# Attention FFN pipeline: context matmuls ahead of two score matmuls, transpose at the end of the step, node bias on VectorE

## The chip, the cores and the metric

One core of a Trainium2 chip runs the whole program. The metric is the device time of one execution in microseconds (us). Engines: PE (TensorE matmuls; PEld are its weight loads), DVE (VectorE), ACT (ScalarE), POOL (GpSimd), SP (its queue issues transfers only).

## The reference, cut to what matters

The program runs six layers over x of 8 x 256 tokens x 128 features: FFN block, attention, the same FFN block, expert block, mamba block, expert block. The change lies in the "FFN" block (it runs twice), which is in truth a graph of six small attention nodes:

```python
for c in range(6):                       # NUM_NOD
    q = ew[c, 0] * (nodes[in_q] @ We[eq] + be[eq])
    k = ew[c, 1] * (nodes[in_k] @ We[ek] + be[ek])
    v = ew[c, 2] * (nodes[in_v] @ We[ev] + be[ev])
    o = _mha(q, k, v, Wq[c], Wk[c], Wv[c], Wo[c])   # 8 heads of 16, softmax
    nodes[c] = act_w[c] * o + q
out = _layernorm(nodes[5], ln_g, ln_b)   # x = x + 0.5 * out
```

## The kernel before, in words

`ffn_phase` is called twice. An item is one node c of one batch b (256 tokens), so 48 items (`ITEMS`) per phase. All engines run the same loop over 55 steps; in step s the stages of seven different items are at work, each a fixed lag behind: `f` (item s, queries and keys), `a` (item s-2, scores for the row maximum), `m` (s-3, the negated maxima), `e` (s-4, transposed scores, exponentials, values), `u` (s-5, the last exponential and the context), `o` (s-6, normalisation and output projection), and from step 47 on `tail` (the last node's layer norm, for batches r = 0 to 7). Each engine executes its list in the order in which it is written; semaphores join them. The order on PE in one step before is

```
tail, scores_t(u,3), scores(a,0), scores_t(e,0), scores(a,1), queries(f), scores(a,2), scores_t(e,1),
scores(a,3), values(m,e), scores(a,4), scores_t(e,2), scores(a,5), output(o), scores(a,6), context(u), scores(a,7)
```

- `scores(a, j)` (L354, 8 per step, 2 bf16 matmuls each) writes `s_bank[j % 2]`; it waits for the `row_max` (DVE, L577) of two pieces before, which reads the same bank.
- `scores_t(e, i)` (L371, 4 per step, 4 bf16 matmuls each) writes `t_bank[i % 2]`; it waits for the `exponent` (ACT, L507) two pieces before. So `scores_t(e, 1)` waits for the exponential of `scores_t(u, 3)`, which stands at the head of the same step. `scores_t(e, 0)` also waits for the row of maxima that ACT sends to `stack` by DMA (L554) a step before.
- `queries` (L388) and `output` (L440, L442) share `mix_bank`; `values` (L403, L410) and `context` (L428, 16 matmuls of 32 columns) share `act_bank`.
- `by_token` (DVE, L585) transposes the context, `invert` (L590) takes the reciprocal of the sums, `normalize` (POOL, L703) multiplies, `by_dim` (DVE, L597) transposes back, then `output` runs and ACT adds the bias and writes the node (L561, between exponentials 1 and 2 of item e). POOL's list is `negate(m)` (L669 and on), `normalize(o)`, `split(f)`.
- DVE's list before: `center(r)` (tail steps only, L603 to L611, waits for `tail`), `by_token(o)`, `row_max` 0, `invert`, `row_max` 1 to 3, `by_dim(o)`, `row_max` 4 to 7, and in the last steps `add(r)` (L618 to L630).

Of the kernel before, what the change touches and what calls it, by code (L numbers as in the profile page):

```python
# [8 lines left out]
ALU = mybir.AluOpType  # L9
# [5 lines left out]
B, N = 8, 256  # L15
# [4 lines left out]
SLOT = 32  # L20
# [236 lines left out]
def ffn_phase(k, w, tag, following=None):  # L257

    nc, d = k.nc, k.d
    with ExitStack() as ctx:  # L260
# [82 lines left out]
        def _(pe):  # L343
# [68 lines left out]
                                                start=True, stop=True)  # L412
                    last.then_inc(s["v_ps"], 1)

            def context(u):

                e, m = (Item(x) if x < ITEMS else None for x in (u.n + 1, u.n + 2))
                pe.wait_ge(s["pt_sb"], u.n * 4 + 4)
                if e:
                    pe.wait_ge(s["v_sb"], e.n + 1)  # L420
                    if m:
                        pe.wait_ge(s["mrow_sb"], m.n + 1)
                elif u.n:
                    pe.wait_ge(s["ct_sb"], u.n)
                for g in range(NG):
                    for half in range(2):
                        for h in range(GROUP):
                            last = nc.tensor.matmul(act_bank[h * SLOT:(h + 1) * SLOT, g * N:(g + 1) * N],  # L428
                                                    v[:, u.two, half, h * NG + g, :],
                                                    pt[:, u.two, g, half, h, :], start=half == 0, stop=half == 1,  # L430
                                                    tile_position=(0, h * SLOT))
                last.then_inc(s["ctx_ps"], 1)

            def output(o):

# [21 lines left out]
            for step in steps:  # L457
                f, a, m = ffn_item(step, 0), ffn_item(step, SCORE_LAG), ffn_item(step, MAX_LAG)
                e, u, o = ffn_item(step, EXP_LAG), ffn_item(step, SUM_LAG), ffn_item(step, OUT_LAG)
                if f and step < EXP_LAG:  # L460
                    queries(f)
                if ending(step, TAIL_LAG) is not None:
                    tail(ending(step, TAIL_LAG))
                if u:
                    scores_t(u, 3)
                if a:
                    scores(a, 0)
                if e:
                    scores_t(e, 0)
                if a:  # L470
                    scores(a, 1)
                if f and step >= EXP_LAG:
                    queries(f)
                if a:
                    scores(a, 2)
                if e:
                    scores_t(e, 1)
                if a:
                    scores(a, 3)
                values(m, e, o)  # L480
                if a:
                    scores(a, 4)
                if e:
                    scores_t(e, 2)
                if a:
                    scores(a, 5)
                if o:
                    output(o)
                if a:
                    scores(a, 6)  # L490
                if u:
                    context(u)
                if a:
                    scores(a, 7)
                if step < 2:
                    for b in range(2 + 2 * step, 4 + 4 * step):
                        front.turn(pe, b)

        @block.scalar
        def _(act):  # L500
# [9 lines left out]
            front.evacuate(act, 0)  # L510
            for step in steps:
                f, m, e = ffn_item(step, 0), ffn_item(step, MAX_LAG), ffn_item(step, EXP_LAG)
                u, o = ffn_item(step, SUM_LAG), ffn_item(step, OUT_LAG)
                if u:
                    exponent(u, 3)
                if e:
# [39 lines left out]
                        .then_inc(s["m_in"], 16)  # L556
                if e:
                    exponent(e, 1)
                if o:
                    act.wait_ge(s["out_ps"], o.n + 1)  # L560
                    nc.scalar.activation(tokens(nodes[o.c + 1], o), mix_bank[:, 0:N], ACT.Identity, bias=w.bo[:, o.c:o.c + 1])\  # L561
                        .then_inc(s["node_sb"], 1)
                if e:
                    exponent(e, 2)
                if step < 2:
                    for pair in range(1 + step, 2 + 2 * step):
# [2 lines left out]
        def _(dve):  # L569
# [7 lines left out]
                nc.vector.tensor_reduce(mx[:, a.two, half, head:head + 2], s_bank[j % 2][:, :, :], AX.X, ALU.max)\  # L577
                    .then_inc(s["mx_sb"], 1)

            def by_token(o):  # L580

                dve.wait_ge(s["ctx_ps"], o.n + 1)
                if o.n:
                    dve.wait_ge(s["cn_sb"], o.n)
                nc.vector.transpose(ct[:, :, :, :].rearrange("p g j e -> p (g j e)"), act_bank[:, :]).then_inc(s["ct_sb"], 1)  # L585

            def invert(o):

                dve.wait_ge(s["ct_sb"], o.n + 1)
                nc.vector.reciprocal(rsum[:, :, :], ct[:, :, :, SUMROW]).then_inc(s["rsum_sb"], 1)  # L590

            def by_dim(o):
# [49 lines left out]
            for p in range(2):  # L642
                rows(p)
            for step in steps:
                a, o = ffn_item(step, SCORE_LAG), ffn_item(step, OUT_LAG)
                if ending(step, TAIL_LAG) is not None:
                    center(ending(step, TAIL_LAG))
                if o:
                    by_token(o)
                for j in range(8):  # L650
                    if a:
                        row_max(a, j)
                    if o and j == 0:
                        invert(o)
                    if o and j == 3:
                        by_dim(o)
                if a and a.n + 2 < STACKS:
                    rows(a.n + 2)
                for r in added.get(ending(step, TAIL_LAG), ()):
# [1437 lines left out]
```

## Time and profile before

| | |
|---|---|
| median of 3 runs | 2119.23 us (2117.08 to 2120.23) |
| the profiled execution | 2119.23 us, span 2117.4 us |
| PE busy | 1961.0 us (93%) |
| DVE busy | 1683.6 us (80%) |
| ACT busy | 1313.8 us (62%) |
| POOL busy | 1170.4 us (55%) |
| the two FFN phases | from about 30 to 477 us and about 810 to 1257 us |

Busy times are sums over the span. A matmul's end is modelled, so the rows' starts and not their lengths tell how dense PE is: the spacing of two starts is what one piece of work takes.

### The profile page before, as it was taken

To read this page: it belongs to the slowest core of one execution; us is meant where nothing else is said; L and a number is where in the kernel's file an instruction comes from. 1 tells how busy PE (TensorE), PEld (TensorE's weight loads), DVE (VectorE), ACT (ScalarE), POOL (GpSimd) and SP (SyncE) were. 2 spreads that over 40 slices of the span, in tenths; PEclk is the share of its full clock that TensorE was granted. 3 is DMA by queue.
4 is the path that set the end of the run, shared out by engine and by line. 5 is a ranking of instruction groups with operands and counts; after the bars stand their busy time and mean duration, and the time that the engine had idled before them with its cause. 6 is when DMAs were issued, how large, how long until landed. Compare 5 with 4: busy or idle time off the path is not lost. (4 is left out here: it accounts for less than half of the span.)

```text
span 2117.4 us, 39266 instructions
## 1 busy us (share of the span) xinstructions
PE 1961.0 (93%) x14044; PEld 1440.9 (68%) x14044; DVE 1683.6 (80%) x2822; ACT 1313.8 (62%) x2591; POOL 1170.4 (55%) x1605
## 2 busy tenths in 40 slices
PE   6999999968999995999999869799999999999978
PEld 5677776646888873677777636587787777877745
DVE  5877777766888875777777766599999999999974
ACT  1566666644777772766666543558577576685543
POOL 2666666615667765666667503264755646646323
PEclk9999999988999996999999979899999999999989
DMA  4666666620000003665666423000000000000000
GB/s 136 159 158 158 159 159 158 149 65 1 2 1 2 2 1 94 156 163 155 162 155 161 124 69 140 1 1 1 1 1 1 1 1 1 1 1 1 1 16 21
DMA packets 147745, 144.86 MB, mean 68 GB/s; under 512 B 14048, under 2 KB 106976, under 8 KB 146912
## 3 DMA queue, kind: packets, MB, share of 16 engines
q1 hardware_dynamic: 127968, 132.91, 23.2%
q10 hardware_dynamic: 19584, 9.44, 2.5%
q8 instruction: 113, 1.85, 0.4%
q14 instruction: 80, 0.66, 0.1%
HBM read 94.07 MB, written 38.80 MB: 63 GB/s over the span
## 5 line engine op out<-in xcount | busy, mean ns | idle before, releaser
L577 DVE TENSOR_REDUCE sb_f_mx<-ps_f_s 128x2 f32<-128x512 f32 x768 | 501.9, 677 | 189.4 <-PE ps_f_s L354 186.3
L507 ACT ACTIVATE sb_f_pt<-ps_f_t 128x1024 f32<-128x1024 f32 x384 | 383.4, 1023 | 164.6 <-PE ps_f_t L371 162.4
L1940 POOL TENSOR_TENSOR sb_mb_h<-sb_mb_h 128x512 f32<-128x512 f32 x128 | 165.0, 1311 | 303.4 <-DVE sb_mb_h L1823 302.3
L354 PE MATMUL ps_f_s<-sb_f_stack 96*128 96x256 bf16 x1536 | 302.2, 279 | 27.8 <-DMA sb_f_stack<-f_scr 13.9
L1818 DVE TENSOR_TENSOR_SCAN sb_mb_h<-sb_mb_da,sb_mb_h 128x1024 f32<-128x1024 f32 x128 | 304.3, 2416 | 2.7 <-ACT sb_mb_da L1678 2.7
L1489 PE MATMUL ps_mb_f<-sb_mb_fc,sb_mb_cw 128*128 128x256 f32 x1280 | 286.8, 381 | 6.7 <-ACT sb_mb_fc L1691 6.6
L1489 PEld LDWEIGHTS ps_mb_f<-sb_mb_fc,sb_mb_cw 128*128 128x128 f32 x1280 | 239.7, 190 | 41.4 <-ACT sb_mb_fc L1691 8.9
L371 PE MATMUL ps_f_t<-sb_f_stack 128*128 128x256 bf16 x1536 | 232.1, 273 | 9.0 <-DMA sb_f_stack<-sb_f_mrow 5.3
L1678 ACT ACTIVATE sb_mb_da<-sb_mb_dl,sb_mb_an 128x255 f32<-128x255 f32 x512 | 211.0, 495 | 31.2 <-DVE sb_mb_h L1818 30.6
L354 PEld LDWEIGHTS ps_f_s<-sb_f_stack 96*128 96x128 bf16 x1536 | 131.8, 99 | 129.1 <-issue 44.0
L428 PE MATMUL ps_f_a<-sb_f_pt,sb_f_v 128*32 128x256 f32 x3072 | 189.1, 387 | 0.0
L371 PEld LDWEIGHTS ps_f_t<-sb_f_stack 128*128 128x128 bf16 x1536 | 146.5, 97 | 37.4 <-DMA sb_f_stack<-sb_f_mrow 12.4
L1811 DVE TENSOR_TENSOR sb_mb_h<-ps_mb_b,sb_mb_dx 128x1024 f32<-128x1024 f32 x128 | 149.9, 1210 | 10.3 <-PE ps_mb_b L1524 10.3
L1823 DVE TENSOR_TENSOR sb_mb_h<-sb_mb_h,ps_mb_c 128x1024 f32<-128x1024 f32 x128 | 148.6, 1200 | 1.6 <-PE ps_mb_c L1524 1.6
L1002 POOL TENSOR_SCALAR sb_at_pr<-sb_at_pr,sb_at_rinv 128x256 f32<-128x256 f32 x128 | 116.1, 927 | 60.8 <-DVE sb_at_rinv L925 60.8
L669 POOL TENSOR_SCALAR sb_f_nmx<-sb_f_mx 128x16 f32<-128x16 f32 x96 | 36.5, 380 | 188.8 <-DVE sb_f_mx L577 188.8
L428 PEld LDWEIGHTS ps_f_a<-sb_f_pt,sb_f_v 128*32 128x32 f32 x3072 | 91.3, 111 | 72.6 <-issue 24.5
L1042 ACT ACTIVATE sb_at_pr<-ps_at_sc,sb_at_nmx 128x256 f32<-128x256 f32 x256 | 118.9, 492 | 5.9 <-DVE sb_at_nmx L919 3.4
L1943 POOL TENSOR_TENSOR sb_mb_h<-sb_mb_h 128x256 f32<-128x256 f32 x128 | 118.6, 948 | 0.0
L690 POOL TENSOR_TENSOR sb_f_r<-sb_f_qf,sb_f_parts 128x512 f32<-128x512 f32 x96 | 113.9, 1186 | 7.7
L695 POOL TENSOR_TENSOR sb_f_parts<-sb_f_r,sb_f_parts 128x512 bf16<-128x512 f32 x96 | 111.7, 1163 | 7.7
L1027 ACT ACTIVATE sb_at_pt<-ps_at_tp 128x512 f32<-128x512 f32 x128 | 69.9, 604 | 66.0 <-PE ps_at_tp L841 66.0
(248 smaller groups left out, 3998.2 us busy)
## 6 DMA issues: line engine op xcount, KB each, us to landing
f_scr<-sb_f_parts SPq DMA_DIRECT2D x96, 384.0 KB, 2.8
sb_f_stack<-f_scr SPq DMA_DIRECT2D x192, 192.0 KB, 3.1
sb_f_stack<-f_scr SPq DMA_DIRECT2D x192, 128.0 KB, 3.2
sb_f_stack<-f_scr SPq DMA_DIRECT2D x192, 64.0 KB, 3.3
sb_f_stack<-sb_f_mrow ACTq DMA_DIRECT2D x96, 96.0 KB
sb_mb_cw<-in_cw SPq DMA_DIRECT2D x1, 5120.0 KB, 19.8
sb_prep_wn<-in_wn SPq DMA_DIRECT2D x6, 512.0 KB, 7.3
sb_m_w<-in_w SPq DMA_DIRECT2D x6, 256.0 KB, 3.3
```

Of the source, the lines that this page charges most:

```text
L354: last = nc.tensor.matmul(s_bank[j % 2][:, h, :], stack[0:ROWS, a.n % STACKS, 0, g * GROUP + pair * 2 + h, half * P:(half + 1) * P], stack ...
L371: last = nc.tensor.matmul(t_bank[i % 2][:, h, :], stack[:, e.n % STACKS, 1, g * GROUP + h, half * P:(half + 1) * P], stack[:, e.n % STACKS ...
L428: last = nc.tensor.matmul(act_bank[h * SLOT:(h + 1) * SLOT, g * N:(g + 1) * N], v[:, u.two, half, h * NG + g, :], pt[:, u.two, g, half, h, ...
L507: nc.scalar.activation(pt[:, e.two, g, half, :, :], t_bank[i % 2][:, :, :], ACT.Exp).then_inc(s["pt_sb"], 1)
L577: nc.vector.tensor_reduce(mx[:, a.two, half, head:head + 2], s_bank[j % 2][:, :, :], AX.X, ALU.max)\
L1042: last = nc.scalar.activation(pr[:, m.two, i, :], sc[h][:, i % 2, :], ACT.Exp, scale=scale, bias=nmx[:, m.two, i:i + 1], accum_out=rsum[:, ...
L1489: last = nc.tensor.matmul(f_bank[(1 + oc // 2) % 2][:, (oc % 2) * N:(oc % 2 + 1) * N], cw[:, ic, tap, oc * P:(oc + 1) * P], fc[:, ic, tap: ...
L1678: last = nc.scalar.activation(da[:, un % 2, c, i, 1:N], dl[:, m.parity, r, c, 1:N], ACT.Exp, scale=an[:, r, c, n:n + 1])
L1811: nc.vector.tensor_tensor(hb[:, c, :, :], b_bank[:, :, :], dx[:, m.parity, r, c:c + 1, :].broadcast_to([P, SG, N]), ALU.mult)\
L1818: nc.vector.tensor_tensor_scan(flat, da[:, un % 2, c, :, :].rearrange("p i n -> p (i n)"), flat, 0.0, ALU.mult, ALU.add).then_inc(s["scan_ ...
L1823: nc.vector.tensor_tensor(hb[:, c, :, :], hb[:, c, :, :], c_bank[:, :, :], ALU.mult).then_inc(s["hc_sb"], 1)
L1940: nc.gpsimd.tensor_tensor(hb[:, c, 0:2, :], hb[:, c, 0:2, :], hb[:, c, 2:4, :], ALU.add).then_inc(s["half_sb"], 1)
```

## The change

On PE, `scores_t(e, 1)` moves ahead of `queries(f)`, `scores_t(e, 2)` ahead of `scores(a, 3)`, `output(o)` ahead of `scores(a, 5)`, and `context(u)` ahead of `scores(a, 6)`. The context is now two calls, one for each half g, with nothing between them. On DVE, `by_token` runs for item u at the end of the step in which its context is computed (it ran at the head of the next step), with the reciprocal straight behind it; `by_dim(o)` comes after `row_max` 1 instead of 3. The bias of the node moves from ACT to DVE, behind `row_max` 4. The order on PE after is

```
tail, scores_t(u,3), scores(a,0), scores_t(e,0), scores(a,1), scores_t(e,1), queries(f), scores(a,2), scores_t(e,2),
scores(a,3), values(m,e), scores(a,4), output(o), scores(a,5), context(u,0), context(u,1), scores(a,6), scores(a,7)
```

```diff
--- before.py
+++ after.py
@@ -412,24 +412,25 @@
                                                 start=True, stop=True)
                     last.then_inc(s["v_ps"], 1)
 
-            def context(u):
+            def context(u, g):
 
                 e, m = (Item(x) if x < ITEMS else None for x in (u.n + 1, u.n + 2))
-                pe.wait_ge(s["pt_sb"], u.n * 4 + 4)
-                if e:
-                    pe.wait_ge(s["v_sb"], e.n + 1)
-                    if m:
-                        pe.wait_ge(s["mrow_sb"], m.n + 1)
-                elif u.n:
-                    pe.wait_ge(s["ct_sb"], u.n)
-                for g in range(NG):
-                    for half in range(2):
-                        for h in range(GROUP):
-                            last = nc.tensor.matmul(act_bank[h * SLOT:(h + 1) * SLOT, g * N:(g + 1) * N],
-                                                    v[:, u.two, half, h * NG + g, :],
-                                                    pt[:, u.two, g, half, h, :], start=half == 0, stop=half == 1,
-                                                    tile_position=(0, h * SLOT))
-                last.then_inc(s["ctx_ps"], 1)
+                if g == 0:
+                    pe.wait_ge(s["pt_sb"], u.n * 4 + 4)
+                    if e:
+                        pe.wait_ge(s["v_sb"], e.n + 1)
+                        if m:
+                            pe.wait_ge(s["mrow_sb"], m.n + 1)
+                    elif u.n:
+                        pe.wait_ge(s["ct_sb"], u.n)
+                for half in range(2):
+                    for h in range(GROUP):
+                        last = nc.tensor.matmul(act_bank[h * SLOT:(h + 1) * SLOT, g * N:(g + 1) * N],
+                                                v[:, u.two, half, h * NG + g, :],
+                                                pt[:, u.two, g, half, h, :], start=half == 0, stop=half == 1,
+                                                tile_position=(0, h * SLOT))
+                if g == NG - 1:
+                    last.then_inc(s["ctx_ps"], 1)
 
             def output(o):
 
@@ -469,28 +470,28 @@
                     scores_t(e, 0)
                 if a:
                     scores(a, 1)
+                if e:
+                    scores_t(e, 1)
                 if f and step >= EXP_LAG:
                     queries(f)
                 if a:
                     scores(a, 2)
                 if e:
-                    scores_t(e, 1)
+                    scores_t(e, 2)
                 if a:
                     scores(a, 3)
                 values(m, e, o)
                 if a:
                     scores(a, 4)
-                if e:
-                    scores_t(e, 2)
-                if a:
-                    scores(a, 5)
                 if o:
                     output(o)
                 if a:
+                    scores(a, 5)
+                if u:
+                    context(u, 0)
+                    context(u, 1)
+                if a:
                     scores(a, 6)
-                if u:
-                    context(u)
-                if a:
                     scores(a, 7)
                 if step < 2:
                     for b in range(2 + 2 * step, 4 + 4 * step):
@@ -510,7 +511,7 @@
             front.evacuate(act, 0)
             for step in steps:
                 f, m, e = ffn_item(step, 0), ffn_item(step, MAX_LAG), ffn_item(step, EXP_LAG)
-                u, o = ffn_item(step, SUM_LAG), ffn_item(step, OUT_LAG)
+                u = ffn_item(step, SUM_LAG)
                 if u:
                     exponent(u, 3)
                 if e:
@@ -556,11 +557,6 @@
                         .then_inc(s["m_in"], 16)
                 if e:
                     exponent(e, 1)
-                if o:
-                    act.wait_ge(s["out_ps"], o.n + 1)
-                    nc.scalar.activation(tokens(nodes[o.c + 1], o), mix_bank[:, 0:N], ACT.Identity, bias=w.bo[:, o.c:o.c + 1])\
-                        .then_inc(s["node_sb"], 1)
-                if e:
                     exponent(e, 2)
                 if step < 2:
                     for pair in range(1 + step, 2 + 2 * step):
@@ -577,16 +573,13 @@
                 nc.vector.tensor_reduce(mx[:, a.two, half, head:head + 2], s_bank[j % 2][:, :, :], AX.X, ALU.max)\
                     .then_inc(s["mx_sb"], 1)
 
-            def by_token(o):
-
-                dve.wait_ge(s["ctx_ps"], o.n + 1)
-                if o.n:
-                    dve.wait_ge(s["cn_sb"], o.n)
+            def by_token(u):
+
+                dve.wait_ge(s["ctx_ps"], u.n + 1)
+                if u.n:
+                    dve.wait_ge(s["cn_sb"], u.n)
                 nc.vector.transpose(ct[:, :, :, :].rearrange("p g j e -> p (g j e)"), act_bank[:, :]).then_inc(s["ct_sb"], 1)
-
-            def invert(o):
-
-                dve.wait_ge(s["ct_sb"], o.n + 1)
+                dve.wait_ge(s["ct_sb"], u.n + 1)
                 nc.vector.reciprocal(rsum[:, :, :], ct[:, :, :, SUMROW]).then_inc(s["rsum_sb"], 1)
 
             def by_dim(o):
@@ -642,18 +635,20 @@
             for p in range(2):
                 rows(p)
             for step in steps:
-                a, o = ffn_item(step, SCORE_LAG), ffn_item(step, OUT_LAG)
+                a, u, o = ffn_item(step, SCORE_LAG), ffn_item(step, SUM_LAG), ffn_item(step, OUT_LAG)
                 if ending(step, TAIL_LAG) is not None:
                     center(ending(step, TAIL_LAG))
-                if o:
-                    by_token(o)
                 for j in range(8):
                     if a:
                         row_max(a, j)
-                    if o and j == 0:
-                        invert(o)
-                    if o and j == 3:
+                    if o and j == 1:
                         by_dim(o)
+                    if o and j == 4:
+                        dve.wait_ge(s["out_ps"], o.n + 1)
+                        nc.vector.tensor_scalar(tokens(nodes[o.c + 1], o), mix_bank[:, 0:N], w.bo[:, o.c:o.c + 1], None,
+                                                ALU.add).then_inc(s["node_sb"], 1)
+                if u:
+                    by_token(u)
                 if a and a.n + 2 < STACKS:
                     rows(a.n + 2)
                 for r in added.get(ending(step, TAIL_LAG), ()):
```

## Rows read from the trace of the kernel before

**Rows 1.** Busy time by window (columns: PE, PEld, DVE, ACT, POOL, PE clock, DMA).
```profile
200.00:250.00 50.00, 50.00 (x479) 35.17 (x479) 38.51 (x70) 35.00 (x57) 32.23 (x63) 1.00 0.64 157
400.00:450.00 50.00, 41.76 (x409) 27.31 (x410) 35.43 (x88) 30.07 (x45) 18.65 (x42) 1.00 0.37 87
```

**Rows 2.** Timeline of DVE: by_token of steps 6, 46, 6, 46 of the two phases.
```profile
76.75 0.71 DVE L585 STREAM_TRANSPOSE sb_f_ct<-ps_f_a 128x512 f32<-128x512 f32 x1
...
402.83 0.70 DVE L585 STREAM_TRANSPOSE sb_f_ct<-ps_f_a 128x512 f32<-128x512 f32 x1
...
857.51 0.70 DVE L585 STREAM_TRANSPOSE sb_f_ct<-ps_f_a 128x512 f32<-128x512 f32 x1
...
1183.42 0.71 DVE L585 STREAM_TRANSPOSE sb_f_ct<-ps_f_a 128x512 f32<-128x512 f32 x1
```

**Rows 3.** Timeline of PE, one step of the first phase (start, length).
```profile
205.92 0.39 PE L354 MATMUL ps_f_s<-sb_f_stack 96*128 96x256 bf16 x2
206.15 0.60 PE L371 MATMUL ps_f_t<-sb_f_stack 128*128 128x256 bf16 x4
...
207.47 0.60 PE L388 MATMUL ps_f_d<-sb_f_node,sb_ffn_wq 128*128 128x256 f32 x2
...
212.14 1.93 PE L428 MATMUL ps_f_a<-sb_f_pt,sb_f_v 128*32 128x256 f32 x32
214.01 0.39 PE L354 MATMUL ps_f_s<-sb_f_stack 96*128 96x256 bf16 x2
```

**Rows 4.** Timeline of ACT and its queue, the same step.
```profile
206.78 1.94 ACT L507 ACTIVATE sb_f_pt<-ps_f_t 128x1024 f32<-128x1024 f32 x2 [1.00 <-PE ps_f_t L371]
...
210.74 0.79 ACTq L554 DMA_DIRECT2D sb_f_stack<-sb_f_mrow  x1
...
212.49 0.47 ACT L561 ACTIVATE sb_f_node<-ps_f_d,sb_ffn_bo 128x256 f32<-128x256 f32 x1
```

**Rows 5.** Timeline, step 50: an exponential and the weight load that waits for it.
```profile
442.01 1.94 ACT L507 ACTIVATE sb_f_pt<-ps_f_t 128x1024 f32<-128x1024 f32 x2 [2.24 <-PE ps_f_t L371]
...
443.09 0.33 PEld L371 LDWEIGHTS ps_f_t<-sb_f_stack 128*128 128x128 bf16 x4 [0.96 <-ACT sb_f_pt L507]
```

**Rows 6.** Timeline of DVE at a step's head.
```profile
206.35 0.69 DVE L577 TENSOR_REDUCE sb_f_mx<-ps_f_s 128x2 f32<-128x512 f32 x1 [1.50 <-PE ps_f_s L354]
206.96 0.71 DVE L585 STREAM_TRANSPOSE sb_f_ct<-ps_f_a 128x512 f32<-128x512 f32 x1
207.59 0.65 DVE L577 TENSOR_REDUCE sb_f_mx<-ps_f_s 128x2 f32<-128x512 f32 x1
```

**Rows 7.** DVE groups that read PSUM, by size (busy, mean ns).
```profile
L577 DVE TENSOR_REDUCE sb_f_mx<-ps_f_s 128x2 f32<-128x512 f32 x768 | 501.9, 677 | 189.4 <-PE ps_f_s L354 186.3
...
L944 DVE TENSOR_TENSOR sb_x<-sb_x,ps_at_vc 128x256 f32<-128x256 f32 x32 | 13.1, 410 | 10.6 <-PE ps_at_vc L867 10.6
...
L220 DVE TENSOR_SCALAR sb_ffn_wq<-ps_prep_ps,sb_prep_ewq 128x128 f32<-128x128 f32 x6 | 2.1, 349 | 3.8 <-PE ps_prep_ps L190 3.8
```

**Rows 8.** Timeline, the wait of scores_t(e,0) for the maxima.
```profile
214.97 0.33 PEld L371 LDWEIGHTS ps_f_t<-sb_f_stack 128*128 128x128 bf16 x4 [0.19 <-DMA sb_f_stack<-sb_f_mrow]
```

**Rows 9.** Timeline of steps 51 and 52 of the first phase.
```profile
453.29 0.12 DVE L618 RECIPROCAL sb_f_rs<-sb_f_sd 128x2 f32<-128x2 f32 x1
...
454.48 1.93 PE L428 MATMUL ps_f_a<-sb_f_pt,sb_f_v 128*32 128x256 f32 x32
...
455.88 0.29 DVE L630 BATCH_NORM_AGGREGATE sb_mv<-sb_f_stx 128x2 f32<-128x6 f32 x2
456.82 0.50 DVE L603 BATCH_NORM_STATS2 sb_f_st<-ps_f_s 128x6 f32<-128x128 f32 x2 [0.64 <-PE ps_f_s L451]
...
458.10 0.70 DVE L585 STREAM_TRANSPOSE sb_f_ct<-ps_f_a 128x512 f32<-128x512 f32 x1
...
459.82 0.45 DVE L597 STREAM_TRANSPOSE sb_f_cf<-sb_f_cn 128x256 f32<-128x256 f32 x1 [0.73 <-POOL sb_f_cn L703]
...
462.38 3.64 PE L428 MATMUL ps_f_a<-sb_f_pt,sb_f_v 128*32 128x256 f32 x32
```

## The prediction

> **What bounds the kernel now.** I read the windows first: in the middle of an FFN phase PE is busy for the whole stretch at a granted clock of 1.00, while DVE, ACT and POOL are busy for 38.5, 35.0 and 32.2 of 50 us [rows 1]. That says PE, but a busy PE is modelled, so I went on to the spacing of starts. The transposes by_token come once per step: from step 6 to step 46 they are (402.83 - 76.75) / 40 = 8.15 us apart in the first phase and (1183.42 - 857.51) / 40 = 8.15 us in the second [rows 2]. The timeline of PE over one step of 8.09 us (205.92 to 214.01) shows where they go [rows 3]: every piece starts when the one before has streamed. From scores_t(u,3) at 206.15 to queries at 207.47 lie two scores_t and two scores, 1.32 us; with a scores at 0.22 (205.92 to 206.15, rounded) a scores_t is 0.44. The context takes 1.87 (212.14 to 214.01). There is no visible wait in that step: the order on PE is such that each matmul finds its bank free. The reader is to see that 8.09 is the sum of PE's own work; a step gets shorter only by work removed from PE or by the 0.06 us of the mean that lies above 8.09, and gets longer by every wait that enters PE's list.
>
> The rest of an FFN phase is a ramp before step 6 and a drain after step 46, in which the stages run empty one by one and the chain context, transpose, normalise, transpose, output sets the pace [rows 9].
>
> All sums are made against the profiled execution, 2119.23 us, which is also the median of the three runs shown (0.1% above the lowest). 0.2% of that, 4.2 us, is what I take a measurement to tell from no change.
>
> **The change part by part.**
>
> *PE's work.* The same matmuls, the same count; the split of the context into two calls adds no instruction between them. Cost 0, as nothing is added: with no wait the new order also sums to 8.09 us.
>
> *scores_t(e,1) behind scores(a,1).* This is the step of my forecast. It needs t_bank[1], which scores_t(u,3) filled at the head of the same step and exponential (u,3) must read first. Before, queries and scores(a,2) lay between. Now it stands in the place of queries, 1.32 us behind the start of scores_t(u,3). The bank comes free later than that: scores_t start to exponential start is 206.78 - 206.15 = 0.63 [rows 3, 4], exponential start to the waiting weight load is 443.09 - 442.01 = 1.08 [rows 5], together 1.71 to 1.72. ACT is free then (it idled 1.00 us ahead of this exponential before, and now has 0.4 us less to do), so it can't be sooner or later by its queue. PE waits 1.72 - 1.32 = 0.40 us in every step; everything behind stands on PE in order and is moved by it.
>
> *scores(a,6) and (a,7) together behind the context.* Before, the context (1.87 us) stood between them and hid row_max 6. Now scores 6, scores 7 (0.22) and scores_t(u,3) (0.44) follow each other, and scores(a',0) of the next step is due 0.22 + 0.23 + 0.44 = 0.89 after the start of scores 6, but needs row_max 6 to have read s_bank[0]: start after 206.35 - 205.92 = 0.43 [rows 3, 6], 0.65 long, and some 0.06 until the load, as behind the exponential [rows 5], so 1.14 to 1.18. A wait of 0.25 to 0.28. It lies between scores_t(u,3) and scores_t(e,1), so it is contained in the 1.72 above, not added: the larger of the two counts. scores(a',1) needs row_max 7, which starts 0.58 behind row_max 6 (DVE's spacing is 0.61, 206.35 to 206.96 [rows 6]) and is free 1.8 after scores 6, just when it is due (1.83). Sum: a step of 8.09 + 0.41 = 8.50 to 8.51.
>
> *by_token at the end of the step.* DVE then runs row_max 7, transpose, reciprocal, row_max 0. The transpose takes its slot of 0.63 (206.96 to 207.59 [rows 6]) as before; the reciprocal now waits for its write, so I count 0.75 for it and 0.16 to the next. row_max 0 starts 2.5 after scores 6, its bank is free at 3.25, and scores(a',2), behind queries, is due at 3.48. Hidden, with 0.2 us to spare; if that cover were gone its excess would add one for one.
>
> *by_dim earlier.* It needs POOL's product, which comes some 2.7 us behind row_max 7; it starts about 3.8 after scores 6, then row_max 2 at 4.25, bank free at 5.0, scores(a',4) due at 5.23. Hidden, spare 0.24. Queued behind it are row_max 2 to 7; output needs it only at 5.5.
>
> *The node's bias on DVE.* ACT loses 0.47 us a step, of which its queue gives back some 0.4 [rows 4], and nothing waits for it: gain 0. DVE gains an operation of 128x256 from PSUM that the trace does not have. Bounds: 0.35 (128x128 from PSUM) and 0.68 (128x512); I take 0.41, the 128x256 row [rows 7]. It waits for output, ends about 7.0 after scores 6, and row_max 5 comes at 6.9 to 7.0, whose bank PE needs only at 8.73. Row_max 5 to 7 are queued behind it; with 0.68 they still clear. Hidden, by about 1 us.
>
> *The DMA of the maxima.* scores_t(e,0) waits for it in some steps (0.19 in [rows 8]); these waits are the 0.06 us between the mean of 8.15 and 8.09. From values to the next scores_t(e,0) PE now has 5.44 us instead of 5.56, but the load of stack, which shares the rings, starts some 0.5 us earlier against it, as queries' evacuation does, and 0.11 of lateness is absorbed by the wait for the exponential. Lower bound 0, upper bound 0.2 a step; I take 0 to 0.02.
>
> *Steps 6 to 46.* 40 x 8.51 = 340.4 against 326.1: +14.3 us per phase. Step 5 has the same wait: +0.4. In steps 47 to 49 the layer norm's transpose and center already stall PE; the earlier by_token fits into that wait (about -0.26 in two of them) and queries no longer does in the third (+0.55): 0.
>
> *The drain.* Here a side effect counts. DVE's list now ends a step with by_token(u), then add(r), add(r+1); and by_token waits for the context. Before, the two adds ran in DVE's idle time while the context was being computed: 453.29 to 456.17, 2.88 us [rows 9]. Now they stand behind the transpose and ahead of center and by_dim of the next step. Before, from the context's end (456.41) to by_dim (459.82) is 3.41. After: 0.05 + transpose and reciprocal 1.05 + adds 2.88 + center 1.28 (456.82 to 458.10) = 5.25. That is +1.8 per step in steps 51 to 53, three times; step 50 starts 0.65 later (values now stands behind two waits for exponentials), step 51 hides part of its share behind other waits (+0.95 at its context), and the last step adds 0.5, as add(6) stands ahead of center(7). Worked through: +5.4 us per phase. Bounds: 0, if DVE is not what the drain waits for, and 3 x 1.8 + 0.65 + 0.5 = 6.6.
>
> *Sum.* 2 x (14.3 + 0.4 + 0 + 5.4) = 40.2; 2119.2 + 40.2 = 2159.4, I say 2159.
>
> **The rivals.**
>
> *A, smaller loss.* The exponential is not the wait that ends last or PE makes up part of it, and only row_max 6 counts: 8.09 + 0.28 = 8.37, 40 x 8.37 - 326.1 = 8.7 per phase, drain 0: 2119 + 17 = 2137. Against it: both latencies are read from rows, and PE has no slack to make up anything.
>
> *B, larger loss.* The maxima's DMA is late too: +0.2 a step, 2 x 40 x 0.2 = 16, and the drain at 6.6: 2178. For it: PE's cover for it shrinks by 0.12 and any lateness above 0.11 is then paid in full. Against it: the loads it competes with start earlier.
>
> *C, faster.* The place of scores_t(e,1) decides. If it is free at 1.32 instead of 1.72 behind scores_t(u,3), the new order runs without waits at 8.09 and its earlier evacuations remove the DMA's waits: 326.1 - 323.6 = 2.5 per phase; the node, written at once instead of behind an exponential, takes some 2 us off the drain: 2119 - 9 = 2110. The point from which it decides is an exponential that releases its bank within 0.7 us of its start; the row says 1.08.
>
> *D, the clock.* PE now waits 0.4 of 8.5 us. If the granted clock fell to 1.2 GHz, the context would take 3.64 instead of 1.93 [rows 9] and the phases would grow by hundreds of us (up to 8 us more in each of 80 steps: over 500). Against it: from 400 to 450 PE was busy for 41.76 of 50 us and the granted clock stayed 1.00, its level of 2.4 GHz [rows 1]. The Trainium skill, Perfetto Trace Analysis, section Matmul Optimizations, says that the matmul engine scales its power with utilization and that matmuls should run back to back; taken strictly it speaks for D, and by the window at 400 the trace does not bear it out for gaps of this size.
>
> *E, nothing.* The waits are modelled gaps and the step stays 8.15: 2119.
>
> **How the numbers follow.** Forecast 0.77; A 0.08; B 0.07; C 0.04; D 0.01; E 0.03. The time is that of the forecast, 2159. A and B bound the range: 2137 to 2178, which leaves out C, D, E and a little of both edges. Faster 0.04, within 0.2% 0.03, slower 0.93.
>
> **What would show it.** by_token (or any line) 8.50 us apart in the middle of both phases, with the granted clock at 1.00. A wait of some 0.2 to 0.4 us of scores_t's weight load for an exponential in every step, and one of about 0.3 of scores' load for a row_max, the two together 0.40 of matmul time. Idle time of DVE ahead of the new add, and none of PE for it. In the drain, the adds between by_token and center, and each phase about 5 us longer from step 50 on. Wrong I would be if the step stayed near 8.1 (then a bank is free earlier than the rows say), if it came out near 8.7 (then the wait is a DMA's or DVE's), or if the drain were shorter (then its pace is set by the context's start and not by DVE).

## The result, and the profile after

The kernel after takes 2154.32 us (median of 6 runs, 2152.77 to 2159.93), the kernel before 2118.70 us measured beside it (6 runs): a ratio of 1.0178, 95% interval 1.0158 to 1.0199. The two medians lie 35.6 us apart, the ratio stands for some 38 us; so after is slower by 36 to 38 us. 2159 was forecast, 40 us more than before, with 2137 to 2178 as the range. The profiled execution of after took 2160.08 us, slower than each of the six, with a span of 2157.8 us, 40.4 us more than the span of before. Where these 40 us lie can be read from the transposes by_token (L581 now), item by item. The first lines of the page say little by themselves: there are 14044 matmuls as before, and PE's busy share is 91% where it was 93%.

```profile
span 2157.8 us, 39266 instructions
...
PE 1972.7 (91%) x14044; PEld 1440.9 (67%) x14044; DVE 1732.0 (80%) x2918; ACT 1293.5 (60%) x2495; POOL 1171.1 (54%) x1605
```

The windows answer to [rows 1]: PE idles for 1.53 of 50 us where it was busy throughout, and its granted clock stays 1.00, its upper level of 2.4 GHz.

```profile
200.00:250.00 50.00, 48.47 (x461) 33.29 (x460) 39.34 (x71) 31.80 (x48) 30.66 (x58) 1.00 0.63 155
```

The timeline of DVE answers to [rows 2]: by_token of items 0 and 40 of the first phase, then of items 0 and 40 of the second.

```profile
79.09 0.71 DVE L581 STREAM_TRANSPOSE sb_f_ct<-ps_f_a 128x512 f32<-128x512 f32 x1
...
419.92 0.71 DVE L581 STREAM_TRANSPOSE sb_f_ct<-ps_f_a 128x512 f32<-128x512 f32 x1
...
880.69 0.71 DVE L581 STREAM_TRANSPOSE sb_f_ct<-ps_f_a 128x512 f32<-128x512 f32 x1
...
1221.14 0.71 DVE L581 STREAM_TRANSPOSE sb_f_ct<-ps_f_a 128x512 f32<-128x512 f32 x1
```

40 steps take 340.83 and 340.45 us, 8.52 and 8.51 each; most are 8.48 apart (8.09 before). Cut at the same transposes, with a phase running from its first to its last layer-norm instruction on DVE (start of L101 to start of the last aggregate of add), the two traces compare like this:

| us | ramp to item 0 | items 0 to 40 | item 40 to the end | phase |
|---|---|---|---|---|
| phase 1 before, after | 48.26, 50.78 | 326.08, 340.83 | 72.92, 78.34 | 447.26, 469.95 |
| phase 2 before, after | 50.52, 51.03 | 325.91, 340.45 | 73.51, 77.74 | 449.94, 469.22 |
| change, both | +3.0 | +29.3 | +9.7 | +42.0 |

The rest of the program gave back 1.6.

Two of these numbers hold some of a lower granted clock. In the first tail step (47) of after's first phase the clock was at its lower level, 1.2 GHz, for some 3 us, and the first matmul group of queries took 0.86 us from start to start (431.97 to 432.83), against 0.43 in the same step of the second phase (1232.62 to 1233.05), where it stayed at the upper one. The window and the two rows of PE:

```profile
431.00:434.00 3.00, 3.00 (x12) 2.15 (x11) 1.24 (x3) 0.52 (x2) 0.00 (x0) 0.50 0.90 216
```
```profile
431.97 1.06 PE L388 MATMUL ps_f_d<-sb_f_node,sb_ffn_wq 128*128 128x256 f32 x2
...
1232.62 0.60 PE L388 MATMUL ps_f_d<-sb_f_node,sb_ffn_wq 128*128 128x256 f32 x2
```

From context to context that step took 12.11 us against 10.50, so 1.6 of the 78.34 us are the clock's. From a phase's first layer-norm instruction to item 0 the mean granted clock was 0.76 and 0.70, before 0.82 and 0.73; part of the growth of the ramp may lie in that; no run separates it.

The timeline of PE over one step answers to [rows 3] (start, length; L354 scores, L371 scores_t, L388 queries, L428 context).

```profile
265.07 0.61 PE L354 MATMUL ps_f_s<-sb_f_stack 96*128 96x256 bf16 x4
265.52 0.60 PE L371 MATMUL ps_f_t<-sb_f_stack 128*128 128x256 bf16 x4
266.34 0.38 PE L354 MATMUL ps_f_s<-sb_f_stack 96*128 96x256 bf16 x2 [0.22 <-DVE sb_f_mx L573]
266.56 0.60 PE L371 MATMUL ps_f_t<-sb_f_stack 128*128 128x256 bf16 x4
267.00 0.38 PE L354 MATMUL ps_f_s<-sb_f_stack 96*128 96x256 bf16 x2
267.24 0.61 PE L371 MATMUL ps_f_t<-sb_f_stack 128*128 128x256 bf16 x4
267.69 0.60 PE L388 MATMUL ps_f_d<-sb_f_node,sb_ffn_wq 128*128 128x256 f32 x2
...
271.68 1.93 PE L428 MATMUL ps_f_a<-sb_f_pt,sb_f_v 128*32 128x256 f32 x32
273.55 0.61 PE L354 MATMUL ps_f_s<-sb_f_stack 96*128 96x256 bf16 x4
```

Read the starts. scores_t(u,3) at 265.52 is followed by scores(a,0) at 266.34, 0.82 later where 0.44 is its own length: a wait of 0.38. The piece scores_t(e,1) starts at 267.24, which is 1.72 behind scores_t(u,3), the very distance that [rows 3 to 5] gave for the exponential. Yet the wait is shown not there but at scores(a,0), and it is longer than the prediction had it (0.25 to 0.28). So the trace of after leaves open which of the two sets the step; that is what the first experiments ask. The timelines of DVE and ACT of the same step answer to [rows 4, 6]:

```profile
265.50 1.29 DVE L573 TENSOR_REDUCE sb_f_mx<-ps_f_s 128x2 f32<-128x512 f32 x2 [1.33 <-PE ps_f_s L354]
266.71 0.71 DVE L581 STREAM_TRANSPOSE sb_f_ct<-ps_f_a 128x512 f32<-128x512 f32 x1
267.45 0.25 DVE L583 RECIPROCAL sb_f_rsum<-sb_f_ct 128x16 f32<-128x16 f32 x1
267.62 1.22 DVE L573 TENSOR_REDUCE sb_f_mx<-ps_f_s 128x2 f32<-128x512 f32 x2
...
271.57 0.48 DVE L648 TENSOR_SCALAR sb_f_node<-ps_f_d,sb_ffn_bo 128x256 f32<-128x256 f32 x1 [0.18 <-PE ps_f_d L443]
```
```profile
266.16 2.06 ACT L508 ACTIVATE sb_f_pt<-ps_f_t 128x1024 f32<-128x1024 f32 x2 [0.92 <-PE ps_f_t L371]
```

The bias takes DVE 0.48 us, of which the next row_max, 0.40 behind its start (271.97), overlaps a part, and it waits 0.18 for output; the exponential starts 0.64 behind scores_t(u,3). For the drain, step 52 of the first phase (DVE, then PE):

```profile
475.86 0.72 DVE L581 STREAM_TRANSPOSE sb_f_ct<-ps_f_a 128x512 f32<-128x512 f32 x1 [1.41 <-PE ps_f_a L428]
476.61 0.25 DVE L583 RECIPROCAL sb_f_rsum<-sb_f_ct 128x16 f32<-128x16 f32 x1
476.78 0.11 DVE L611 RECIPROCAL sb_f_rs<-sb_f_sd 128x2 f32<-128x2 f32 x1
...
479.59 0.30 DVE L623 BATCH_NORM_AGGREGATE sb_mv<-sb_f_stx 128x2 f32<-128x6 f32 x2
479.81 0.46 DVE L596 BATCH_NORM_STATS2 sb_f_st<-ps_f_s 128x6 f32<-128x128 f32 x2
...
481.05 0.43 DVE L590 STREAM_TRANSPOSE sb_f_cf<-sb_f_cn 128x256 f32<-128x256 f32 x1
```
```profile
473.85 1.93 PE L428 MATMUL ps_f_a<-sb_f_pt,sb_f_v 128*32 128x256 f32 x32
...
481.63 0.99 PE L441 MATMUL ps_f_d<-sb_f_node,sb_ffn_we 128*128 128x256 f32 x2 [5.04 <-DVE sb_f_cf L590]
```

From the context's end (475.78) to by_dim (481.05) are 5.27 us; [rows 9] had 3.41. The two adds (476.78 to 479.8) stand in between, and PE waits 5.04 us.

### The profile page after: what moved, and what is told of

Read it like the earlier page. It is cut to its first block and busy times, and to the rows that moved or that the text cites. A ratio compares the mean times of both kernels' runs of the same rounds, so it can differ in the third digit from the quotient of the medians.

```text
span 2157.8 us, 39266 instructions
## 1 busy us (share of the span) xinstructions
PE 1972.7 (91%) x14044; PEld 1440.9 (67%) x14044; DVE 1732.0 (80%) x2918; ACT 1293.5 (60%) x2495; POOL 1171.1 (54%) x1605
## 5 line engine op out<-in xcount | busy, mean ns | idle before, releaser
L573 DVE TENSOR_REDUCE sb_f_mx<-ps_f_s 128x2 f32<-128x512 f32 x768 | 494.6, 674 | 161.8 <-PE ps_f_s L354 160.4
L354 PE MATMUL ps_f_s<-sb_f_stack 96*128 96x256 bf16 x1536 | 287.3, 280 | 42.7 <-DVE sb_f_mx L573 23.5
L371 PE MATMUL ps_f_t<-sb_f_stack 128*128 128x256 bf16 x1536 | 235.7, 276 | 10.8 <-ACT sb_f_pt L508 6.0
L354 PEld LDWEIGHTS ps_f_s<-sb_f_stack 96*128 96x128 bf16 x1536 | 136.6, 99 | 151.1 <-issue 84.0
L428 PE MATMUL ps_f_a<-sb_f_pt,sb_f_v 128*32 128x256 f32 x3072 | 188.3, 386 | 0.8 <-ACT sb_f_v L546 0.8
L371 PEld LDWEIGHTS ps_f_t<-sb_f_stack 128*128 128x128 bf16 x1536 | 142.2, 98 | 47.7 <-DMA sb_f_stack<-sb_f_mrow 9.5
L428 PEld LDWEIGHTS ps_f_a<-sb_f_pt,sb_f_v 128*32 128x32 f32 x3072 | 91.5, 110 | 72.7 <-issue 24.8
L681 POOL CAST sb_f_parts<-sb_f_qf 128x512 bf16<-128x512 f32 x96 | 60.7, 632 | 98.2 <-ACT sb_f_qf L524 98.2
```

Source lines behind the costliest of these rows:

```text
L354: last = nc.tensor.matmul(s_bank[j % 2][:, h, :], stack[0:ROWS, a.n % STACKS, 0, g * GROUP + pair * 2 + h, half * P:(half + 1) * P], stack ...
L371: last = nc.tensor.matmul(t_bank[i % 2][:, h, :], stack[:, e.n % STACKS, 1, g * GROUP + h, half * P:(half + 1) * P], stack[:, e.n % STACKS ...
```

## The experiments

Each is timed against the kernel before on the same chip. The median of before was 2116.93 us beside experiments 1 to 4, 2114.24 beside 5 to 8, 2115.53 beside 9 and 2119.42 beside 10 and 11, so across these groups the ratios compare and the times only roughly. "Step" is the commonest distance of two by_token.

**1 to 3: which wait sets the step.** The first puts only the context back between scores 6 and 7:

```diff
-                if u:
-                    context(u, 0)
-                    context(u, 1)
                 if a:
                     scores(a, 6)
+                if u:
+                    context(u, 0)
+                    context(u, 1)
+                if a:
                     scores(a, 7)
```

> The kernel after, with one thing put back: the context stands between scores 6 and scores 7 again. Theory X (the exponential): scores_t(e,1) waits for exponential (u,3), 1.72 us behind scores_t(u,3) against a slot of 1.32, whatever row_max does: the step stays 8.48 to 8.49 us and the time that of the kernel after, 2154 (2150 to 2158). Theory R (row_max 6): the wait of scores(a,0) for row_max 6 that the trace after shows (0.38 us) is what sets the step and the exponential is only near it: the step falls to about 8.11, 80 steps by 0.37, to about 2125.

Measured: 2158.14 us, ratio 1.0181 (1.0159 to 1.0202), step 8.48. No gain at all. Its timelines of PE and of weight loads show the wait in its new place:

```profile
256.12 0.60 PE L371 MATMUL ps_f_t<-sb_f_stack 128*128 128x256 bf16 x4
256.56 0.38 PE L354 MATMUL ps_f_s<-sb_f_stack 96*128 96x256 bf16 x2
...
257.84 0.61 PE L371 MATMUL ps_f_t<-sb_f_stack 128*128 128x256 bf16 x4 [0.24 <-ACT sb_f_pt L509]
```
```profile
257.83 0.33 PEld L371 LDWEIGHTS ps_f_t<-sb_f_stack 128*128 128x128 bf16 x4 [0.52 <-ACT sb_f_pt L509]
```

scores(a,0) follows at once (0.44) and scores_t(e,1) waits for the exponential; the distance is again 1.72. Theory X holds: the exponential alone suffices. The time lies at the upper edge of X's range, as the mean step is 8.61 and 8.57; the last section takes that up.

The second puts scores_t(e,1) back and leaves the context ahead of scores 6 and 7; the reciprocal leaves by_token and is issued behind row_max 0 again, as in the kernel before:

```diff
-                if e:
-                    scores_t(e, 1)
                 if f and step >= EXP_LAG:
                     queries(f)
                 if a:
                     scores(a, 2)
+                if e:
+                    scores_t(e, 1)
...
-                dve.wait_ge(s["ct_sb"], u.n + 1)
+            def invert(o):
```

> The kernel after, with scores_t(e,1) back behind queries and scores(a,2), and the reciprocal back behind row_max 0 so that the later scores(a,2) does not meet a new wait. scores 6 and 7 still stand together behind the context. Theory X: only a wait of 0.28 us for row_max 6 is left, the step falls to 8.37, time 2145. Theory R: the wait for row_max 6 is 0.38 by itself, the step stays 8.47, time 2153. If the two waits were added and not side by side, both this kernel and the one with the context put back would fall by about half of the loss, to some 2138.

Measured: 2153.01 us, ratio 1.0162 (1.0147 to 1.0177), step 8.44. Theory X's 8.37 is wrong here, R's 8.47 nearly right: row_max 6 alone suffices too. Its timelines of PE and of DVE, where row_max 6 starts at 254.58:

```profile
254.60 0.60 PE L371 MATMUL ps_f_t<-sb_f_stack 128*128 128x256 bf16 x4
255.42 0.38 PE L354 MATMUL ps_f_s<-sb_f_stack 96*128 96x256 bf16 x2 [0.22 <-DVE sb_f_mx L573]
```
```profile
254.58 1.29 DVE L573 TENSOR_REDUCE sb_f_mx<-ps_f_s 128x2 f32<-128x512 f32 x2 [1.32 <-PE ps_f_s L354]
```

From scores_t(u,3) to scores(a,0) are again 0.82. So each of the two moves costs nearly the whole loss of the middle, and together they cost no more than one: two waits side by side, each about 0.4 us.

The third puts both back and leaves the reciprocal where after has it:

```diff
-                if e:
-                    scores_t(e, 1)
                 if f and step >= EXP_LAG:
                     queries(f)
                 if a:
                     scores(a, 2)
+                if e:
+                    scores_t(e, 1)
...
-                if u:
-                    context(u, 0)
-                    context(u, 1)
                 if a:
                     scores(a, 6)
+                if u:
+                    context(u, 0)
+                    context(u, 1)
+                if a:
                     scores(a, 7)
...
-                dve.wait_ge(s["ct_sb"], u.n + 1)
+            def invert(o):
```

> The kernel after, with both put back on PE (context between scores 6 and 7, scores_t(e,1) behind scores(a,2)); DVE's list as after. Both theories: no wait for row_max 6 or the exponential is left. DVE now runs transpose and reciprocal ahead of row_max 0, whose bank comes free 2.70 us behind scores 7 where scores(a,2) is due at 2.41: a wait of 0.29, step 8.38. With the drain at +5.4 to 6 per phase: 2119 + 2 x (40 x 8.38 - 326.1) + 11 = 2148. If the straight reciprocal costs nothing: 8.09, 2126.

Measured: 2139.91 us, ratio 1.0103 (1.0086 to 1.0121), step 8.30. A third wait comes up behind the two, as forecast, though shorter (0.22 instead of 0.29), which makes most of the 8 us between 2148 and the time measured: the reciprocal ahead of row_max 0 makes scores(a,2) late. Timelines of DVE and of weight loads:

```profile
251.88 0.71 DVE L582 STREAM_TRANSPOSE sb_f_ct<-ps_f_a 128x512 f32<-128x512 f32 x1
252.62 0.25 DVE L584 RECIPROCAL sb_f_rsum<-sb_f_ct 128x16 f32<-128x16 f32 x1
252.79 1.22 DVE L574 TENSOR_REDUCE sb_f_mx<-ps_f_s 128x2 f32<-128x512 f32 x2
```
```profile
253.47 0.11 PEld L354 LDWEIGHTS ps_f_s<-sb_f_stack 96*128 96x128 bf16 x2 [0.46 <-DVE sb_f_mx L574]
```

Row_max 0 starts at 252.79 and the weight load that needs its bank 0.68 later. No run puts back the reciprocal alone; the kernels of experiments 5 to 8, where it stands behind row_max 0, have a step of 8.09, but they differ in more. As 8.30 less 0.22 is 8.08, the moves of scores_t(e,2) and of output, which this kernel keeps, cost nothing in the middle.

**4: the drain.** Only the order of the adds and by_token on DVE:

```diff
-                if u:
-                    by_token(u)
                 if a and a.n + 2 < STACKS:
                     rows(a.n + 2)
                 for r in added.get(ending(step, TAIL_LAG), ()):
                     add(r)
+                if u:
+                    by_token(u)
```

> The kernel after, with add(r) ahead of by_token(u) at the end of DVE's list. Nothing changes in steps 6 to 46. Theory D (the drain is lengthened by the adds that stand between by_token and center): each phase is shorter by 5 to 6 us, and also keeps the gain of a transpose that no longer stands behind center: time 2154 - 12 = 2142 (2138 to 2145). Rival: the drain is set by PE's slower clock there and by the context: 2152 to 2155.

Measured: 2141.81 us, ratio 1.0113 (1.0098 to 1.0129). Theory D holds, number and all. From item 40 to the end the phases take 70.5 and 71.5 us (78.3 and 77.7 after). That is 14.0 us less in the two, more than the 9.7 by which they had grown against before: the transpose no longer stands behind center, as it did in before, and that gain now shows. Its timeline of DVE in step 52, behind a context that ends at 471.67 (469.74 + 1.93):

```profile
472.90 0.70 DVE L581 STREAM_TRANSPOSE sb_f_ct<-ps_f_a 128x512 f32<-128x512 f32 x1
473.63 0.25 DVE L583 RECIPROCAL sb_f_rsum<-sb_f_ct 128x16 f32<-128x16 f32 x1
473.80 0.43 DVE L596 BATCH_NORM_STATS2 sb_f_st<-ps_f_s 128x6 f32<-128x128 f32 x2
...
475.01 0.44 DVE L590 STREAM_TRANSPOSE sb_f_cf<-sb_f_cn 128x256 f32<-128x256 f32 x1
```

3.34 us from the context's end to by_dim, where after has 5.27.

**5 to 8: parts of the change in the kernel before.** by_token at the end of the step, ahead of the adds; then behind them; then also the bias on DVE behind row_max 5; and the bias alone. Experiment 5 has its by_token ahead of the adds:

```diff
-                if o:
-                    by_token(o)
...
+                if u:
+                    by_token(u)
                 for r in added.get(ending(step, TAIL_LAG), ()):
                     add(r)
```

> The kernel before, with one thing of the change: by_token runs for item u at the end of DVE's step, ahead of the adds; PE's and ACT's lists, and the reciprocal behind row_max 0, stay as before. Steps 6 to 46 unchanged at 8.09. Theory D: the adds now stand between by_token and center in the drain, about +5 us per phase, less 0.6 in each of three tail steps where the transpose fits into DVE's wait: 2119 + 8 = 2127. Rival (the drain is not paced by DVE): 2115 to 2119.

Measured: 2123.47 us, ratio 1.0039 (1.0026 to 1.0051), 8 us more than before, as Theory D had it. Experiment 6 has it behind them:

```diff
                 for r in added.get(ending(step, TAIL_LAG), ()):
                     add(r)
+                if u:
+                    by_token(u)
```

> As the one before, but the adds run ahead of by_token. Theory D: the transpose starts as soon as the context is there and no longer behind tail and center: about -1.3 us in each of three drain steps and -0.6 in three tail steps, per phase: 2119 - 11 = 2108 (2105 to 2113). Rival: no difference, 2119.

Measured: 2110.08 us, ratio 0.9980 (0.9970 to 0.9989). The place of the adds, nothing else, is the 13 us between these two, and also the 12 to 13 between after and experiment 4. But the gain of the second is 4 us, not 11. Experiment 7 adds the bias on DVE to it, experiment 8 has the bias alone:

```diff
-                if o:
-                    act.wait_ge(s["out_ps"], o.n + 1)
-                    nc.scalar.activation(tokens(nodes[o.c + 1], o), mix_bank[:, 0:N], ACT.Identity, bias=w.bo[:, o.c:o.c + 1])\
-                        .then_inc(s["node_sb"], 1)
...
+                    if o and j == 5:
+                        dve.wait_ge(s["out_ps"], o.n + 1)
+                        nc.vector.tensor_scalar(tokens(nodes[o.c + 1], o), mix_bank[:, 0:N], w.bo[:, o.c:o.c + 1], None,
+                                                ALU.add).then_inc(s["node_sb"], 1)
```

> As the one before, and the node's bias on DVE behind row_max 5. In the middle it is hidden (DVE idles 0.40 us ahead of row_max 6). In the drain the node no longer waits for an exponential (PE waited 1.3 us for it at 449.4): another -1 to -2 us per phase: 2105 (2101 to 2110). If it delays row_max 6 enough to matter, the step would grow above 8.09.

Measured (7): 2112.99 us, ratio 0.9992 (0.9983 to 1.0000). No gain over experiment 6, but 2.9 us more.

> The kernel before with the node's bias on DVE behind row_max 5 and nothing else. My sum for it: 0 in the middle, -1 to -2 us per phase in the drain: 2116 (2114 to 2119). Rival: DVE's longer operation (0.49 us in the trace after) holds row_max 6 and PE waits for it: above 2120.

Measured (8): 2118.45 us, ratio 1.0020 (1.0011 to 1.0029). The bias alone costs some 4 us instead of gaining. The step stays 8.09, so PE does not wait for it in most steps, and the rival's way is not seen; in the profiled execution the second phase's mean step is 8.23, with more waits of weight loads for the maxima's DMA (7.0 us between 850 and 1180, 3.1 before). Whether the bias causes these is open. So in both pairs the kernel with the bias on DVE is the slower one, by 3 to 4 us, and why is not shown.

**9: a sizing question.** Why the wait for row_max 6 was 0.38 and not 0.28.

```diff
+                if a:
+                    pe.wait_ge(s["stack0"], 16 * len(RUNS) * (a.n + 1))
                 if u:
                     scores_t(u, 3)
```

> As the kernel with scores_t(e,1) late, with the wait of scores(a,0) for its stack load moved ahead of scores_t(u,3), so that scores(a,0) has the one wait for row_max 6. In the kernel with scores_t(e,1) late scores(a,0) started 0.81 to 0.84 us after the start of row_max 6, where a scores with one wait starts 0.68 to 0.70 after its row_max. Theory W (a piece with two waits starts some 0.1 us later): the wait falls from 0.38 to 0.25 to 0.28, the step from 8.44 to 8.33, 80 steps: 2153 - 9 = 2144. Rival (row_max 6 comes after idle time and is simply slower to release): the step stays 8.44, 2153.

Measured: 2151.52 us, ratio 1.0175 (1.0160 to 1.0190), step 8.42. The piece does start sooner: scores_t(u,3) at 253.53, row_max 6 at 253.51, scores(a,0) at 254.26. Timelines of DVE, PE and weight loads:

```profile
253.51 1.29 DVE L575 TENSOR_REDUCE sb_f_mx<-ps_f_s 128x2 f32<-128x512 f32 x2 [1.33 <-PE ps_f_s L354]
```
```profile
254.26 0.39 PE L354 MATMUL ps_f_s<-sb_f_stack 96*128 96x256 bf16 x2
```
```profile
256.05 0.11 PEld L354 LDWEIGHTS ps_f_s<-sb_f_stack 96*128 96x128 bf16 x2 [0.28 <-DVE sb_f_mx L575]
```

Scores(a,0) comes 0.73 behind scores_t(u,3) instead of 0.82, and 0.75 behind the start of row_max 6 instead of 0.84 (254.58 to 255.42 in experiment 2). Mechanism W is seen, its 0.09 us too; but the step gives back only 0.02 and the time is not told apart from that of experiment 2, as scores(a,2) now waits for row_max 0, the end of DVE's chain of row_max 6, 7, transpose, row_max 0 (the third row).

**10 and 11: a version that beats both.** In the trace of experiment 6 the reciprocal stood behind center in the drain (transposed at 456.97, reciprocal at 458.85). Here it stands straight behind by_token(u) in the steps of the drain:

```diff
-                    if o and j == 0:
+                    if o and j == 0 and ffn_item(step - 1, SCORE_LAG):
                         invert(o)
...
+                if u and not a:
+                    invert(u)
```

> The kernel with the adds ahead of by_token (PE's order of before), and in the steps without scores (50 and on) the reciprocal straight behind the transpose instead of behind center. In the trace of that kernel the reciprocal waited 1.9 us behind the transpose (456.97 to 458.85) and by_dim for POOL's product behind it. By the chain it starts at once now and by_dim directly behind center: about 0.9 us less in each of three steps, per phase: 2110 - 5 = 2105. Rival: center or PE's clock set the pace of the drain: 2110.

Measured: 2105.66 us, ratio 0.9939 (0.9924 to 0.9954): faster than before by some 13 us. Against experiment 6 the two phases are shorter by 4.3 us from item 40 to the end (135.6 against 139.9), close to the 5 expected. Timeline of DVE, step 52 of the first phase:

```profile
455.14 0.72 DVE L585 STREAM_TRANSPOSE sb_f_ct<-ps_f_a 128x512 f32<-128x512 f32 x1 [1.31 <-PE ps_f_a L428]
455.89 0.25 DVE L590 RECIPROCAL sb_f_rsum<-sb_f_ct 128x16 f32<-128x16 f32 x1
456.06 0.43 DVE L603 BATCH_NORM_STATS2 sb_f_st<-ps_f_s 128x6 f32<-128x128 f32 x2
...
457.27 0.43 DVE L597 STREAM_TRANSPOSE sb_f_cf<-sb_f_cn 128x256 f32<-128x256 f32 x1
```

2.20 us from the context's end (453.14 + 1.93 = 455.07) to by_dim, against 3.41 in [rows 9]. With the bias on DVE in these steps only:

```diff
-                if o:
+                if o and step < ITEMS + SCORE_LAG:
                     act.wait_ge(s["out_ps"], o.n + 1)
...
+                    if o and j == 3 and not a:
+                        dve.wait_ge(s["out_ps"], o.n + 1)
+                        nc.vector.tensor_scalar(tokens(nodes[o.c + 1], o), mix_bank[:, 0:N], w.bo[:, o.c:o.c + 1], None,
+                                                ALU.add).then_inc(s["node_sb"], 1)
```

> As the one before, and the node's bias on DVE in the steps from 50 on only (ACT writes it in all others). PE waited 1.32 us for ACT's node at 449.0 in the trace with the adds first, once per phase; the other drain steps did not wait for it. Expected 1 to 2.5 us less than the one before: 2103. Rival: DVE, which now has to wait for output ahead of the adds, gives it back: 2105 to 2108.

Measured: 2107.15 us, ratio 0.9946 (0.9930 to 0.9961). Its rival holds: no further gain, and the 2103 expected is missed.

## Why the prediction was right, and which terms were off

- *PE sets the step, each wait in its list is paid.* Right. The middle was forecast at +14.3 us per phase and came out at +14.75 and +14.54; step 8.51 against 8.48 most often and 8.51 to 8.52 in the mean. In the first experiment the wait is exactly where [rows 3 to 5] put it, and the distance is 1.72 as they said.
- *The wait of scores(a,0) for row_max 6, "0.25 to 0.28, contained".* It does not add to the other; the size was off: 0.38. Two things are in it: the row_max behind idle time is longer (0.69, as in [rows 6], where 0.65 was the lower term), and a scores with a second wait restarts 0.09 later (experiment 9). With its right size it does not lie inside the exponential's wait but level with it. What the prediction did not have: undoing the move that it called decisive gains nearly nothing (experiment 2), because another wait of the same length stands beside it. Rival A's step of 8.37, with row_max 6 as the only wait, would have been 8.44 (experiment 2).
- *by_token hidden with 0.2 us to spare.* Right in after, since scores(a,2) is late anyway; with PE's order put back the cover is gone and 0.22 us show (experiment 3). In experiment 9, which has neither the exponential's wait nor 0.09 us of row_max 6's, PE waits for row_max 0 too.
- *by_dim and the bias hidden.* In the middle of after PE waits for neither. DVE's new operation is 0.48, not 0.41. That the bias costs nothing in all is not shown: no run takes it out of after, and in the kernels with PE's order of before it cost 3 to 4 us (experiments 7 and 8).
- *The maxima's DMA, 0 to 0.02.* A little more: the mean step lies 0.03 to 0.04 above the commonest, 8.48, if all of that is put down to it.
- *The drain, +5.4 per phase and the tail steps at 0.* The mechanism is shown by its undoing in experiment 4 and its doing in experiment 5. The size was too large, and its agreement with the first phase is luck. Item 40 to the end grew by 5.42 and 4.23 us, and 1.6 of the 5.42 are the lower clock of one tail step; without it they are 3.8. The 5.4 cannot be redone from the shares that the prediction lists for its steps (0.65, 0.95, 1.8, 0.5) either. The chain from the context's end to by_dim was forecast at 5.25 and is 5.27, in part because two errors cancel: transpose and reciprocal take 0.92 instead of 1.05, the adds 3.03 instead of 2.88.
- *The ramp, +0.4.* It grew by 2.5 and 0.5 in the one execution. Kernels with before's PE order have 48.0 to 50.6, those with after's 49.0 to 51.6, so 2.5 is within what varies between executions, and the clock was lower in it. The sum of 40.2 came so near to the 40.4 of the profiled execution because errors offset each other: the ramp was 2.2 and the middle 0.7 too small, the drain 1.1 too large, and the rest of the program gave back 1.6. Against the 36 to 38 us of the other six executions it was 2 to 5 us too large.
- *Rivals.* A rests on PE making up a part, C on a bank free at 1.32: neither is seen. B's DMA waits stay small in after (weight loads waited for the maxima 2.0 us in all between 100 and 400 us, 3.8 before), but they are in experiment 1. D: the granted clock stayed at 1.00 in the middle with PE idling 3% of the time. The Trainium skill, Perfetto Trace Analysis, section Matmul Optimizations, says that the matmul engine scales its power with utilization and that matmuls should therefore run back to back in batches; for waits of 0.4 us in every 8.5 us the trace does not bear out a loss. In the tail steps, where PE waits longer (1.25 and 0.61 us in step 47), the clock fell in the first phase of after and not in the second, with the same waits.

The forecasts for the experiments missed more than once. 11 us were expected of experiment 6 and it gave 4, since the reciprocal stays behind center, which had been overlooked; experiment 10 sets that right. The bias was taken to be worth 1 to 2 us per phase, and no run shows that. The step of experiment 3 was forecast 0.08 too long, and the 0.09 us of experiment 9 were expected to shorten the step by 0.11.

## What to carry to other kernels

In a list executed in order, what counts of a piece is the distance to the one that must free its bank: start to start, with both hand-overs in it, against the work that stands between. When several such distances are within 0.1 us of each other, undoing one move alone does not tell its cost; undo them one by one and together. And look at what an engine did in the time in which it now waits: the adds cost nothing in the time in which DVE waited for the context; behind that wait they stood on the chain of the drain.

## What the runs showed of the hardware that was not expected

- A scores starts 0.68 us after the start of the row_max that it waits for where that row_max follows other work (experiment 3: 252.79 to 253.47). Behind idle time it was 0.84 with a second wait, for the load of stack, in the same piece (experiment 2) and 0.75 once the second wait was moved away (experiment 9). The profile puts the idle time of the weight load down to issue in experiment 2 and to DVE in experiment 9.
- The lateness of a small DMA may depend on where the large ones stand. In experiment 1 scores_t(e,0) came 5.14 us behind values, and the weight loads waited for the maxima's DMA for 10.2 us in all between 100 and 400 us (after: 2.0 us in all). In experiment 3 it came 5.13 us behind, and no such wait is among its waits; there scores(a,2)'s wait stands between queries and values (2.50 us apart, 1.83 in experiment 1), so the transfer of stack, which follows queries, ran that much earlier against it. That this is the cause is an inference from these two; it was not tried by itself.
